# Attention state as 64x64 blocks, heads in the order 0, 2, 1, 3, and a new order of steps on four engines

### What does this kernel compute?

```python
# xn: (b, t, 256); H = 4 heads, DK = DV = 64
q = (xn @ Wq).reshape(b, t, H, DK); k = (xn @ Wk)...; v = (xn @ Wv)...
gk = log_sigmoid(xn @ Wgk1 @ Wgk2 + bgk2) / 16            # decay per feature
def step(h, inp):                                          # h: (b, H, DK, DV)
    qt, kt, vt, gt = inp
    h = h * exp(gt)[..., None] + kt[..., :, None] * vt[..., None, :]
    return h, einsum('bhk,bhkv->bhv', qt, h)
o = scan(step, 0, (q * DK ** -0.5, k, v, gk))
g = (xn @ Wg).reshape(b, t, H, DV)
o = rmsnorm(o, rms_w) * (g * sigmoid(g))                   # per head
x = x + o.reshape(b, t, 256) @ Wo
x = x + (leaky_relu(layernorm(x) @ W1 + b1, 0.01) ** 2 @ W2 + b2)
```

### What was edited?

`U` multiplies each head's own keys and values alone: eight matmuls with 64 stationary columns and 64 moving ones in place of four with 128 and 128. The two heads of a pair are written to the two halves of the partitions, so `S` is a tile of 64 columns for each pair, scaled in three broadcast multiplications in place of six with a mask. The values step writes head 2m+p to bank p and partitions 64m, first all four products with the scores, then four 64x64 products with the state in place of two 128x128 ones. So the heads leave in the order 0, 2, 1, 3, and the columns of `Wg` and the rows of `Wo` are loaded in that order by four and two transfers in place of one each. The lists of steps of TensorE, ScalarE, VectorE and GpSimd are new.

```diff
--- before.py
+++ after.py
@@ -51,16 +51,16 @@
 STAGE = {name: n - 1 for n, names in enumerate((FRONT, FIRST, SECOND, THIRD)) for name in names}
 LOOPED = (3, 15)
 ORDER_PE = (
-    "kv0 kv1 U> sc0 q den va0 sc1 num va1 sc2 ut va2 xt ms0 lo ms1 z01 v01 wo2 wo01 q0 q1 v2 h0 u2t k0 w10 w11 w12 w13 w14 "
-    "w15 k1 w2a ktr w2b w2c g0 g1 ").split()
+    "kv0 U> sc0 kv1 q va0 sc1 den va1 sc2 va2 xt ms0 ut ms1 num lo v01 wo2 wo01 z01 h0 v2 q0 q1 u2t k0 w10 w11 w12 w13 w14 "
+    "w15 k1 w2a w2b w2c g0 ktr g1 ").split()
 ORDER_ACT = (
-    "sq0> sq1> lm0> l2>> zl> lm1> X> zab0> zab1> zex> zln> vc> xn2> hl0> hl1> ep> hl2> em> hl3> hs0> hl4> hl5> hs1> hs2> "
-    "hn> ktm> eg0> eg1> ek0 ek1 xo eq xn ").split()
+    "vc> zln> xn2> hl0> hl1> ep> hl2> em> hs0> hl3> hl4> hl5> hs1> hn> hs2> eg0> ktm> eg1> ek0 ek1 eq xo l2> sq0 sq1 lm0 xn "
+    "lm1 X zl zab0 zab1 zex ").split()
 ORDER_DVE = (
-    "ekv0 ekv1 S at0 zn sta1 at1 tq u at2 rec ow0 ow1 ex y og x1 sta2 u2 scan dec lk0 qt0 lk1 zmx kt0 sta0 kt1 qt1 lk2 nm0 "
+    "ekv0 S at0 ekv1 zn at1 sta1 at2 tq u rec ex ow0 ow1 og y x1 sta2 u2 scan dec qt0 lk0 qt1 zmx kt0 sta0 lk1 nm0 kt1 lk2 "
     "add sta3 egc ").split()
 ORDER_POOL = (
-    "xh> xb> r0> hg> r3> r1 r2 ").split()
+    "r3>> r1> xb> r2> xh> r0> hg> ").split()
 
 
 def fusion_layer(nc, A, out):
@@ -190,8 +190,8 @@
             w.hid_at = at
             w.hid = work([P, MC, T])
             w.ktm = work([P, 2, D], at)
-            w.S = work([P, 3, KC, P], at + 2 * D)
-            w.AT = work([P, 2, KC, P], at + 2 * D + 3 * KC * P)
+            w.S = work([P, 3, KC, C], at + 2 * D)
+            w.AT = work([P, 2, KC, P], at + 2 * D + 3 * KC * C)
 
             w.em = w.gb
             w.sq = w.ga
@@ -395,7 +395,7 @@
                 pair(PAIRS - 2 + par, par, par == 0)
 
         block = ctx.enter_context(nc.Block())
-        N_CONST, N_LATE, N_W, N_FFN = 10, 14, 8, 7
+        N_CONST, N_LATE, N_W, N_FFN = 10, 14, 12, 7
 
 
 
@@ -455,8 +455,12 @@
             sp.dma_start(slots[0].h1[0:TXT, 2, :], A["txt"][0:TXT, :]).then_inc(txt_ready[0], 16)
             sp.dma_start(xs[1][0:C, :], A["x"][C:2 * C, :]).then_inc(x_ready[1], 16)
             sp.dma_start(x2s[1], A["x2"][P:2 * P, :].rearrange("p (m l) -> p m l", m=KC)).then_inc(x_ready[1], 16)
-            for dst, n in ((Wv, "Wv"), (Wq, "Wq"), (Wk, "Wk"), (Wg, "Wg")):
+            for dst, n in ((Wv, "Wv"), (Wq, "Wq"), (Wk, "Wk")):
                 weight_(dst, n)
+            for k in range(KC):
+                for r in range(2):
+                    sp.dma_start(Wg[:, k, r * P:(r + 1) * P].rearrange("p (m d) -> p m d", m=2),
+                                 A["Wg"][k * P:(k + 1) * P, :].rearrange("p (m r d) -> r p m d", m=2, r=2)[r]).then_inc(w_ready, 16)
             ffn(raw_g[:, 0:FC, :], A["w_gate"][0:FC * P, :].rearrange("(a p) b -> p a b", p=P))
             ffn(raw_g[0:FH, FC, :], A["w_gate"][FC * P:FF, :])
             ffn(raw_g[FH:P, FC, :], A["w_gate"][FC * P:FF, :])
@@ -464,7 +468,10 @@
             ffn(raw_u[0:FH, FC, :], A["w_up"][FC * P:FF, :])
             ffn(raw_u[FH:P, FC, :], A["w_up"][FC * P:FF, :])
             ffn(raw_d, A["w_down"].rearrange("(a p) b -> p a b", p=P))
-            for dst, n in ((Wo, "Wo"), (W1, "W1"), (W2, "W2")):
+            for m in range(2):
+                sp.dma_start(Wo[C * m:C * m + C, :, :],
+                             A["Wo"][P * m:P * (m + 1), :].rearrange("(r d) n -> d r n", r=2)).then_inc(w_ready, 16)
+            for dst, n in ((W1, "W1"), (W2, "W2")):
                 weight_(dst, n)
             sp.dma_start(b1c[:], A["b1"]).then_inc(w_ready, 16)
             sp.dma_start(slots[1].h1[0:TXT, 2, :], A["txt"][TXT:2 * TXT, :]).then_inc(txt_ready[1], 16)
@@ -658,8 +665,10 @@
                 pe.wait_ge(gw_ready, j * 2 + 1)
                 for c in range(2):
                     for m in range(KC):
-                        last = mm(bk[1][:, (2 * c + m) * P:(2 * c + m + 1) * P], w.ktm[:, c, m * P:(m + 1) * P],
-                                  w.v[:, c, m * P:(m + 1) * P], start=True, stop=True)
+                        for p in range(2):
+                            h = slice((2 * m + p) * C, (2 * m + p + 1) * C)
+                            last = mm(bk[1][C * p:C * p + C, (2 * c + m) * C:(2 * c + m + 1) * C], w.ktm[:, c, h],
+                                      w.v[:, c, h], start=True, stop=True, skip_group_check=True)
                 last.then_inc(U_done, 1)
 
             def scores(c):
@@ -690,13 +699,14 @@
                     if c == 0:
                         pe.wait_ge(S2_ready, j + 1)
                     for m in range(KC):
-                        o = bk[m]
-                        if c:
-                            mm(o[:, t0:t0 + n], w.S[:, c - 1, m, :], w.qt[:, m, t0:t0 + n], start=True, stop=False,
-                               skip_group_check=True)
                         for p in range(2):
-                            last = mm(o[C * p:C * p + C, t0:t0 + n], w.v[0:n, c, (2 * m + p) * C:(2 * m + p + 1) * C],
-                                      w.AT[0:n, p, m, 0:n], start=(c == 0), stop=True, skip_group_check=True)
+                            last = mm(bk[p][C * m:C * m + C, t0:t0 + n], w.v[0:n, c, (2 * m + p) * C:(2 * m + p + 1) * C],
+                                      w.AT[0:n, p, m, 0:n], start=True, stop=(c == 0), skip_group_check=True)
+                    for m in range(KC) if c else ():
+                        for p in range(2):
+                            rows = slice(C * p, C * p + C)
+                            last = mm(bk[p][C * m:C * m + C, t0:t0 + n], w.S[rows, c - 1, m, :], w.qt[rows, m, t0:t0 + n],
+                                      start=False, stop=True, skip_group_check=True)
                     last.then_inc(o_done, 1)
                 return step
 
@@ -1188,11 +1198,9 @@
 
             def S(w, bk, j, q, s):
                 dve.wait_ge(U_done, j + 1)
-                for m in range(KC):
-                    U0, U1 = bk[1][:, m * P:(m + 1) * P], bk[1][:, (2 + m) * P:(3 + m) * P]
-                    stt(w.S[:, 0, m, :], U0, w.cd[:, m, 0:1], headblk[:], ALU.mult, ALU.mult)
-                    stt(w.S[:, 1, m, :], U0, w.cd[:, m, 1:2], headblk[:], ALU.mult, ALU.mult)
-                    last = stt(w.S[:, 2, m, :], U1, w.cd[:, m, 2:3], headblk[:], ALU.mult, ALU.mult)
+                U = bk[1][:, 0:4 * C].rearrange("p (c m d) -> p c m d", c=2, m=KC)
+                for n, c in enumerate((0, 0, 1)):
+                    last = tt(w.S[:, n, :, :], U[:, c, :, :], w.cd[:, :, n:n + 1].to_broadcast([P, KC, C]), ALU.mult)
                 last.then_inc(S1_ready, 1)
                 dve.wait_ge(S1_ready, j + 1)
                 tt(w.S[:, 1, :, :], w.S[:, 1, :, :], w.S[:, 2, :, :], ALU.add).then_inc(S2_ready, 1)
```

### What did one profiled run look like?

The page is one execution under the profiler, slowest core; times in us unless marked ns, Lnnn a source line. Parts: engine busy times, 40 slices in busy tenths (PEclk is TensorE's granted clock), DMA queues, the critical chain, the costliest instruction groups (busy, mean ns, idle before and its releaser), DMA issues.

```text
span 1018.3 us, 14915 instructions
## 1 busy us (share of the span) xinstructions
PE 914.5 (90%) x4985; PEld 641.3 (63%) x4990; DVE 686.3 (67%) x1674; ACT 470.5 (46%) x880; POOL 268.4 (26%) x239
## 2 busy tenths in 40 slices
PE   4689999999999999999999999999989977666794
PEld 3466767677777777676767677777756543334352
DVE  3777677766767676767677766767645534888584
ACT  1234453535444444444453535344433135887690
POOL 2212222212131313122222212131312012664087
PEclk9799999999999999999999999999969999999898
DMA  6500000000000000010000000000000000000023
GB/s 177 150 1 18 7 24 1 25 1 24 0 24 0 24 0 24 0 24 13 10 24 0 24 0 24 0 24 0 3 1 1 1 1 1 0 0 1 1 98 118
DMA packets 18140, 22.05 MB, mean 22 GB/s; under 512 B 2765, under 2 KB 14526, under 8 KB 18110
## 3 DMA queue, kind: packets, MB, share of 16 engines
q1 hardware_dynamic: 18110, 21.66, 7.4%
HBM read 16.20 MB, written 5.46 MB: 21 GB/s over the span
## 4 chain that ended last, share of the span: by engine, by line
PE 41%; issue 27%; DVE 12%; POOL 11%; ACT 3%; SPq 2%; DMA 2%; POOLq 0%; DVEq 0%; ACTq 0%
PE bank L732 12%; PE bank L721 11%; PE bank L616 6%; POOL wts L1439 4%; PE bank L759 3%; PE bank L557 2%; POOL arena L1413 2%; DVE arena L1096 2%; DVE arena L1271 1%; POOL wts L1448 1%; POOL arena L1401 1%; PE bank L602 1%; DVE arena L1244 1%; PE bank L661 1%; POOL wts L1441 1%
## 5 line engine op out<-in xcount | busy, mean ns | idle before, releaser
L1401 POOL TENSOR_TENSOR arena<-arena,poolc 128x3 f32<-128x3 f32 (+1 forms) x48 | 38.8, 808 | 487.6 <-DVE arena L1108 487.6
L732 PE MATMUL bank<-wts,arena 128*128 128x256 f32 (+1 forms) x576 | 129.5, 379 | 0.7 <-ACT arena L955 0.7
L616 PE MATMUL bank<-arena,wts 128*128 128x333 f32 x384 | 120.0, 448 | 1.5 <-DVE arena L1174 0.8
L732 PEld LDWEIGHTS bank<-wts,arena 128*128 128x128 f32 (+1 forms) x576 | 100.1, 176 | 24.0 <-issue 1.2
L721 PE MATMUL bank<-arena,wts 128*128 128x333 f32 x384 | 112.9, 450 | 1.2 <-ACT arena L948 0.2
L643 PE MATMUL bank<-wts,arena 128*128 128x256 f32 x384 | 94.2, 389 | 5.2 <-DVE arena L1227 5.2
L721 PEld LDWEIGHTS bank<-arena,wts 128*128 128x128 f32 x384 | 72.2, 191 | 42.1 <-ACT arena L948 9.5
L616 PEld LDWEIGHTS bank<-arena,wts 128*128 128x128 f32 x384 | 71.5, 190 | 30.8 <-DVE arena L1174 1.3
L643 PEld LDWEIGHTS bank<-wts,arena 128*128 128x128 f32 x384 | 70.7, 191 | 29.6 <-DVE arena L1227 11.3
L1259 DVE TENSOR_TENSOR h<-bank,arena 128x256 f32 (+3 forms) x48 | 17.3, 416 | 94.7 <-PE bank L732 94.7
L955 ACT ACTIVATE arena<-bank,b1c 128x333 f32<-128x333 f32 x96 | 51.3, 534 | 39.3 <-PE bank L721 39.3
(11 more groups left out here) (184 smaller groups left out, 1841.2 us busy)
## 6 DMA issues: line engine op xcount, KB each, us to landing
arena<-in_x SPq DMA_DIRECT2D x32, 256.0 KB, 3.5
out<-wts SPq DMA_DIRECT2D x16, 256.0 KB
wts<-in_W SPq DMA_DIRECT2D x2, 768.0 KB, 9.4
arena<-in_txt SPq DMA_DIRECT2D x16, 77.0 KB
out<-wts SPq DMA_DIRECT2D x16, 77.0 KB
arena<-in_w_down SPq DMA_DIRECT2D x1, 704.0 KB, 7.9
arena<-in_w_gate SPq DMA_DIRECT2D x1, 640.0 KB, 7.2
arena<-in_w_up SPq DMA_DIRECT2D x1, 640.0 KB, 6.6
```

The costliest lines, as they stand in the source:

```text
L616: last = mm(bk[b][:, 0:T], W[:, k, m * P:(m + 1) * P], w.xn[:, k, 0:T], start=(k == 0), stop=(k == KC - 1))
L732: last = mm(bk[2 - t][0:n, 0:D], w.hid[:, k, t0:t0 + n], W2[:, k, :], start=(k == 0), stop=(k == MC - 1), skip_group_check=True)
L1401: g.tensor_tensor(w.rs[:, 0, 0:n], w.pw[:, 0, 0:n], poolc[:, 0:n], ALU.pow).then_inc(sem_r, 1)
```

### What were the times without the change?

| | before |
|---|---|
| the profiled execution's own time | 1020.09 us |
| its span | 1018.3 us, 14915 instructions |
| PE busy | 914.5 us (90%) |
| PE weight loads (PEld) | 641.3 us (63%) |
| DVE busy | 686.3 us (67%) |
| ACT busy | 470.5 us (46%) |
| POOL busy | 268.4 us (26%) |
| mean granted TensorE clock | 0.975 of full |

### Did it help?

Faster: a run takes 2.4% less time than it did.

The changed kernel takes 995.08 us (median of 4 runs, 993.48 to 999.68) against 1020.14 us of the kernel before (4 runs, 1018.89 to 1020.57): a ratio of 0.9758, 95% interval 0.9727 to 0.979.

The account below looks back on a forecast made before the run. TensorE was taken to bound the sixteen turns: 0.5 us of its own work plus 0.9 from the order less a 0.7 stall, net 0.7 us a turn, 11 us in sixteen. Forecast 1008 us, between 996 and 1019.

Parts of the forecast that it names:

- That TensorE bounds the turns and VectorE's shorter state step counts for nothing: Sixteen turns: TensorE busy 49.24 of 50 us, VectorE 35.03, so VectorE's shorter state step is off the path.
- The saving in TensorE's own work, 0.5 us a turn: State product 0.1 to 0.2 us saved, second and third chunks' values 0.3 to 0.6, less 0.2 in the first chunk.
- The 0.2 us that the first chunk was to give back: First chunk's values: perhaps 0.2 us a turn lost, as products no longer alternate between the array's halves.
- The new order's gains of 0.9 us a turn: Steps put between the gate's two products and ahead of the output product take 0.9 us a turn off waits.
- its new stall of 0.7: Third chunk's values right behind their scores, without the transposes between: a stall of about 0.7 us a turn.
- The sum, 0.7 us in sixteen turns, 11 us: Net 0.5 + 0.9 - 0.7 = 0.7 us a turn saved, 11 us in sixteen turns.
- The ends, "a little either way": Ends of the kernel, where turns are bound by chains: a little either way; longer permuted weight transfers lie in start-up.
- The way to a slower kernel, small records that don't overlap and cost 0.11 us each: TensorE's small records: 1 us a turn more while the new stall stands, about 1028 us; chance of slower 0.15.

### Why the prediction had the direction right and the size wrong

The forecast was 1008 us with a range from 996 to 1019; measured were 995.08 us. The main cause of the gain is that TensorE computes the attention state and its use in 64x64 blocks which run side by side in the array. In a turn the state product fell from 0.99 to 0.61 us, the second chunk's values from 1.46 to 0.97 and the third's from 1.32 to 0.72: 1.47 us of the 1.59 us by which a turn got shorter (47.79 to 46.20 us). Of the 1.47 us, 1.19 are read from the blocks' own records (0.38 from the state product, 0.81 from its use); 0.28 come from the products of the values with the scores, which kept their shape and now stand together; this split is read from the rows and no run tests it. The blocks alone, with the old order of steps, took 1.02 us off a turn, since other steps grew by 0.43.

- **That TensorE bounds the turns and VectorE's shorter state step counts for nothing: right in the main.** TensorE was busy 49.24 of 50 us before and 49.08 after. Making VectorE's state step 0.60 us longer in the changed kernel moved a turn by 0.07 us only, so VectorE's saved time is not the main cause. It isn't wholly off the path either: with the new order and the old state step, 2.02 us in place of 0.92, the first chunk's values waited 0.27 us a turn.

- **The saving in TensorE's own work, 0.5 us a turn: this step failed.** It measured 1.47 us. The estimate took the rate of records that use half of the array's rows (0.055 us at 77 columns), scaled it with the columns to about 0.09 us at 128 for the values, and used it as it stood for the state product, whose records have 64 columns. The 64x64 products with the state came every 0.0475 us at 128 columns (8 in 0.38 us) and every 0.0375 us at 77, and the records of the state product every 0.038 us. In the trace the 64x64 records start in fours, within 0.02 us, so a quarter of the array leaves room for more than one neighbour, and the half-array rate does not tell that. Scaling from 77 columns was also too dear for the half array itself: records of 128 columns on half of it, in the trace of before, came every 0.074 us (128 rows, 64 columns of the array: 8 in 0.59) and every 0.08 (64 rows, 128 columns: 8 in 0.64). The state product was put at 0.1 to 0.2 us saved and gave 0.38; the values of the last two chunks were put at 0.3 to 0.6 and gave 1.09.

- **The 0.2 us that the first chunk was to give back did not come:** 0.59 us before, 0.60 after. Its products no longer alternate between halves, but only two in a row write the same one. With the state product's loop turned so that four matmuls in a row write the same half, it took 0.89 us in place of 0.61, a turn 0.28 us more and the kernel 999.43 us; so the overlap of the halves is shown for that product. For the products with the state it is read from the starts of their records and was not tested by an edit.

- **The new order's gains of 0.9 us a turn and its new stall of 0.7: right in size, the first in part by luck.** The steps that got shorter with the order gave 1.31 us: 0.54 at the output product and the step before it, 0.24 ahead of the gate's second product, 0.35 at the transposes ahead of the hidden layer and the step before them, 0.18 in smaller ones. The forecast named only the first two. Other steps got 0.40 us longer, which it left out; 0.91 us is what remains. The third chunk's values idle for 0.70 us behind their scores, whose step is 0.77 us longer. But the order is worth this only together with the blocks. The new order with the old products kept the turn at 47.79 us and took 1024.29 us, 0.5% more than before, since the longer state step of VectorE held the first chunk's values by 0.27 us. The blocks with the old order took 1001.82 us, 1.8% less, with a turn of 46.77 us, since 0.23 us of a new wait for ScalarE's squares came in. Each part takes away a wait that the other one brings; 0.50 of the 0.57 us a turn that the two have beyond the sum of each alone are these two waits.

- **The sum, 0.7 us in sixteen turns, 11 us: too small through that one term.** Thirteen regular turns alone gave 20.7 us. With 1.46 us for TensorE's work (the 1.47 less 0.01 in the first chunk) in place of 0.5 the forecast's own terms give 1.66 us a turn; 1.59 were measured.

- **The ends, "a little either way": too small as well, and opposite.** From the last regular turn to the end the trace has 8.4 us less, 8.0 of them in the two turns with fewer sequences to work on. Some 4 to 5 us of that are the clock's (a mean of 0.90 over 98.46 us before, 0.94 over 90.47 us now). The start-up is longer by 8.7 us in the profiled run, which is the longest one. The forecast placed the longer transfers of the permuted weights there and gave them no cost; with them a product of TensorE behind VectorE's work on the last layer's weights starts 2.2 us later (39.86 in place of 37.69 us), also with the old order (40.10), and not with the new order and the old transfers (37.75). The new order brings a wait of 4.32 us ahead of the key product, there also with the old products (4.33) and not with the old order (0.79). About 4.5 us are a stretch of 9 us at half clock, which two kernels with the same order and transfers don't show; their start-up is 4.8 and 5.7 us longer than before. What it costs in the other three runs of the changed kernel, of 993.48 to 995.12 us, no trace shows.

- **The way to a slower kernel, small records that don't overlap and cost 0.11 us each: did not happen.** Even with its loop turned against the overlap, the state product's records came every 0.056 us. The time given for this way was also added up wrong: 1 us more, 0.9 less and 0.7 more are 0.8 us a turn, about 13 us in sixteen turns and 1033 us, not 1028.

### What carries over to other kernels?

When an engine bounds a stage, find a row with the very shape that the change will use before scaling from another one: on TensorE a record of a 64x64 product took 0.0475 us where one with 64 rows and 128 columns of the array took 0.08. Where records are grouped, ask what part of a saving is the grouping's: 0.28 of 1.47 us here. Issue products for different parts of the array one behind the other, and check with the loops in the other order. Judge a new order of steps together with the change that it goes with: here the order alone was worth nothing and the two together more than the sum, because each removed a wait that the other brought in. And look at what splitting a transfer delays behind it: four in place of one cost some 2 us of start-up here.

### What did the runs show of the hardware?

How neighbours are ordered moves the time of equal records: 16 float32 records of 64 columns took 0.61 us when the halves of the array's columns alternate after each matmul and 0.89 us when they alternate once. Two matmuls in a row on the same half cost nothing: the first chunk's 8 records of 128 columns took 0.60 us in that order and 0.59 alternating. A full 128x128 product's records of 128 columns came every 0.124 us (8 in 0.99), those with 128 rows and 64 columns of the array every 0.074 (8 in 0.59), those with 64 rows and all columns every 0.08 (8 in 0.65), those with 64 rows and 64 columns every 0.0475.

Passing between the whole array and a part of it took about 0.1 us each time, by these rows. Eight records of 256 columns on the whole array take 1.73 us between others on the whole array (12 in 2.59). Ahead of a product on part of it, or behind one, they took 1.82 and 1.84 us in the kernel before; with part-array products on both sides, 1.93 in the changed kernel and 1.92 with the blocks in the old order. The page "TensorEngine Tiling (Array Packing)" of the Trainium skill, under "Key Properties", says that a change of tiling mode drains the engine; these differences agree with it, and nothing here shows that they have no other reason.

In the changed kernel's start-up the granted clock stood at half from 75 to 84 us though PE was busy all that time (9.00 of 9.00 us). A wait of 4.32 us had ended at 62.84 us; with the same wait (4.33 us) in two kernels of the same order the clock was whole from 70 to 100 us, so the wait alone doesn't account for it.
